# Last step of the hidden units' quantisation on GpSimd, with a new order of the steps

## The diff under test

The last instruction of `hq` moves from VectorE to GpSimd for all sixteen sequences, with a semaphore between the two. ORDER is new from its third line to its end; its last lines are shown, the others are of the same kind and hold the same steps.

```diff
@@ ORDER
...
-    ks.3.1 hc.2.1.0 hc.2.0.3 down.3.1.1 h.2.0 qs.3.1 zn.3.0 z_moments.3.1 h.2.1 hq.2.0 zn.3.1 hc.2.1.1 hc.2.1.2
-    hc.2.1.3 zT.3.0 zT.3.1 hqT.2.0 qc.3.0 hq.2.1 qc.3.1 kc.3.0 kc.3.1 h.2.2 s1.3.0 s1.3.1 s2.3.0 s2.3.1 hqT.2.1
-    p1.3.0 h.2.3 hq.2.2 p2.3.0 vc.3.0 p1T.3.0 hqT.2.2 c2s.3.0 hq.2.3 p1.3.1 a.3.0 ffn.2.0 p2.3.1 s2c.3.0 g.3.0
-    mix.3.0 vc.3.1 p1T.3.1 mixT.3.0 hqT.2.3 c2s.3.1 a.3.1 ffn.2.1 s2c.3.1 g.3.1 quant.3.0 mix.3.1 dT.3.0 mixT.3.1
-    hc.3.0.0 hc.3.0.1 hc.3.0.2 hc.3.0.3 h.3.0 h.3.1 quant.3.1 hq.3.0 dT.3.1 hc.3.1.0 hc.3.1.1 hc.3.1.2 hc.3.1.3
-    hqT.3.0 hq.3.1 h.3.2 hqT.3.1 h.3.3 hq.3.2 hqT.3.2 hq.3.3 hqT.3.3 ffn.3.0 ffn.3.1
...
+    z_moments.3.1 hc.2.0.3 zn.3.0 dT.2.1 hc.2.1.0 hc.2.1.1 hc.2.1.2 h.2.0 zT.3.0 zn.3.1 qc.3.0 h.2.1 hq.2.0 hc.2.1.3
+    kc.3.0 zT.3.1 hqT.2.0 hq.2.1 h.2.2 qc.3.1 kc.3.1 hqT.2.1 h.2.3 hq.2.2 s1.3.0 s2.3.0 s1.3.1 p1.3.0 p2.3.0 hqT.2.2
+    vc.3.0 p1T.3.0 s2.3.1 hq.2.3 p1.3.1 ffn.2.0 p2.3.1 c2s.3.0 vc.3.1 a.3.0 s2c.3.0 g.3.0 p1T.3.1 mix.3.0 mixT.3.0
+    hqT.2.3 c2s.3.1 a.3.1 ffn.2.1 s2c.3.1 quant.3.0 g.3.1 dT.3.0 mix.3.1 mixT.3.1 hc.3.0.0 hc.3.0.1 hc.3.0.2
+    hc.3.0.3 h.3.0 quant.3.1 h.3.1 dT.3.1 hq.3.0 hc.3.1.0 hc.3.1.1 hc.3.1.2 hc.3.1.3 hqT.3.0 h.3.2 hq.3.1 hqT.3.1
+    h.3.3 hq.3.2 hqT.3.2 hq.3.3 ffn.3.0 hqT.3.3 ffn.3.1
@@ semaphores
+        silr_ready = Signal(sem("rounded_hidden_ready"), told("hq"))
@@ GpSimd
+            def quantised_hidden(g, b):
+
+                silr_ready.wait(pool, g, ("hq", b))
+                silq_ready.raised_by(pool.tensor_scalar(silb[:, b % 2, :], sil[:, b, :], MAGIC, 127.0,
+                                                        ALU.subtract, ALU.min))
@@ GpSimd, the table work
-                "z_moments": last_deviations("z_moments"), "s2c": difference, "mixT": last_deviations("mixT")}
+                "z_moments": last_deviations("z_moments"), "hq": quantised_hidden, "s2c": difference, "mixT": last_deviations("mixT")}
@@ VectorE, quantised_hidden
                 token_scales(g, am)
-                fsteps.link(dve, dve.tensor_scalar(sil[:, b, :], sil[:, b, :], am[:, 1, :], MAGIC,
-                                                     ALU.mult, ALU.add))
-                silq_ready.raised_by(dve.tensor_scalar(silb[:, b % 2, :], sil[:, b, :], MAGIC, 127.0,
-                                                       ALU.subtract, ALU.min))
+                silr_ready.raised_by(dve.tensor_scalar(sil[:, b, :], sil[:, b, :], am[:, 1, :], MAGIC,
+                                                       ALU.mult, ALU.add))
                 fsteps.link(dve, dve.tensor_scalar(am[:, 2, :], am[:, 3, :], qscale[:, 1:2], None, ALU.mult))
```

More of the change, by code:

```diff
@@ L158 @@
     warm.0.16 warm.0.17 warm.0.18 warm.0.19 warm.0.20 small.0 tables.0 loads.0 agg.0 norm.0.0 warm.0.21 warm.0.22
[L159 to L217, removed]
@@ L218 @@
-    scores.3.5 sm.3.5.0 zT.2.0 hq.1.0 pk.3.7 wo.2.7 nm.3.5.0 tk.3.6 pT.3.4.0 pT.3.4.1 sm.3.5.1 qc.2.0 hs.2.1.1
-    ss.3.7.1 scores.3.6 hqT.1.0 sm.3.6.0 pv.3.5 xn.2.1.1 pv.3.6 hT.2.1.1 rot.3.7.0 kc.2.0 o.3.4 sm.3.6.1 rot.3.7.1
-    pv.3.7 nm.3.5.1 tq.3.7 hq.1.1 gu.2.1.1.0 gu.2.1.1.1 tk.3.7 nm.3.6.0 pT.3.5.0 pT.3.5.1 gu.2.1.1.2 hqT.1.1
-    scores.3.7 sm.3.7.0 nm.3.6.1 sm.3.7.1 o.3.5 down.2.1.1 s1.2.0 pT.3.6.0 nm.3.7.0 z_moments.2.1 pT.3.6.1 zn.2.1
-    s2.2.0 h.1.2 wo.3.4 p1.2.0 nm.3.7.1 wo.3.5 zT.2.1 p2.2.0 h.1.3 hq.1.2 vc.2.0 o.3.6 p1T.2.0 hs.3.1.0 qc.2.1
@@ L223 @@
-    kc.2.1 pT.3.7.0 pT.3.7.1 wo.3.6 s1.2.1 c2s.2.0 a.2.0 xn.3.1.0 s2.2.1 o.3.7 hqT.1.2 hq.1.3 s2c.2.0 hT.3.1.0
-    p1.2.1 wo.3.7 p2.2.1 hqT.1.3 g.2.0 ffn.1.0 vc.2.1 mix.2.0 p1T.2.1 vs.3.0 hs.3.1.1 c2s.2.1 a.2.1 vs.3.1 xn.3.1.1
-    s2c.2.1 mixT.2.0 gu.3.1.0.0 gu.3.1.0.1 quant.2.0 ks.3.0 hT.3.1.1 g.2.1 mix.2.1 gu.3.1.0.2 gu.3.1.1.0 dT.2.0
-    mixT.2.1 hc.2.0.0 gu.3.1.1.1 qs.3.0 quant.2.1 gu.3.1.1.2 down.3.1.0 hc.2.0.1 z_moments.3.0 hc.2.0.2 dT.2.1
-    ks.3.1 hc.2.1.0 hc.2.0.3 down.3.1.1 h.2.0 qs.3.1 zn.3.0 z_moments.3.1 h.2.1 hq.2.0 zn.3.1 hc.2.1.1 hc.2.1.2
@@ L228 @@
-    hc.2.1.3 zT.3.0 zT.3.1 hqT.2.0 qc.3.0 hq.2.1 qc.3.1 kc.3.0 kc.3.1 h.2.2 s1.3.0 s1.3.1 s2.3.0 s2.3.1 hqT.2.1
-    p1.3.0 h.2.3 hq.2.2 p2.3.0 vc.3.0 p1T.3.0 hqT.2.2 c2s.3.0 hq.2.3 p1.3.1 a.3.0 ffn.2.0 p2.3.1 s2c.3.0 g.3.0
-    mix.3.0 vc.3.1 p1T.3.1 mixT.3.0 hqT.2.3 c2s.3.1 a.3.1 ffn.2.1 s2c.3.1 g.3.1 quant.3.0 mix.3.1 dT.3.0 mixT.3.1
-    hc.3.0.0 hc.3.0.1 hc.3.0.2 hc.3.0.3 h.3.0 h.3.1 quant.3.1 hq.3.0 dT.3.1 hc.3.1.0 hc.3.1.1 hc.3.1.2 hc.3.1.3
-    hqT.3.0 hq.3.1 h.3.2 hqT.3.1 h.3.3 hq.3.2 hqT.3.2 hq.3.3 hqT.3.3 ffn.3.0 ffn.3.1
+    warm.0.23 norm.0.1 yT.0.0.0 warm.0.24 sct.1 sst.1 spk.1 ss.0.0.0 sxn.1 pq.0.0 rot.0.0.0 pk.0.0 ss.0.0.1 ss.0.1.0
@@ new lines @@
+    yT.0.0.1 pq.0.1 rot.0.0.1 rot.0.1.0 pk.0.1 stx.1 pv.0.0 spq.1 pk.0.2 pv.0.1 ss.0.1.1 pq.0.2 rot.0.1.1 tq.0.0
+    sco.1 ss.0.2.0 pq.0.3 tk.0.0 sdw.1 pk.0.3 hank.1 tq.0.1 sct.2 rot.0.2.0 scores.0.0 ss.0.2.1 sm.0.0.0 vprime.1
+    sm.0.0.1 b1.0 nm.0.0.0 rot.0.2.1 nm.0.0.1 tk.0.1 agg.1 pv.0.2 pT.0.0.0 tq.0.2 ss.0.3.0 pv.0.3 tk.0.2 scores.0.1
+    norm.1.0 yT.1.0.0 sm.0.1.0 ss.0.3.1 pT.0.0.1 scores.0.2 pq.1.0 rot.0.3.0 nm.0.1.0 sm.0.1.1 sm.0.2.0 rot.0.3.1
+    spk.2 nm.0.1.1 tq.0.3 o.0.0 pq.1.1 pk.1.0 tk.0.3 sst.2 pT.0.1.0 pT.0.1.1 scores.0.3 ss.1.0.0 sm.0.2.1 o.0.1
@@ new lines @@
+    sxn.2 w1g.0 nm.0.2.0 rot.1.0.0 pT.0.2.0 nm.0.2.1 sm.0.3.0 ss.1.0.1 wo.0.0 sm.0.3.1 ss.1.1.0 nm.0.3.0 wo.0.1
+    tq.1.0 pT.0.2.1 pk.1.1 rot.1.0.1 nm.0.3.1 magnitudes.0 stx.2 hs.0.0.0 rot.1.1.0 o.0.2 xn.0.0.0 spq.2 pT.0.3.0
+    tk.1.0 wo.0.2 hT.0.0.0 pT.0.3.1 rounding.0 gu.0.0.0.0 gu.0.0.0.1 tq.1.1 gu.0.0.0.2 ss.1.1.1 rot.1.1.1 o.0.3
+    down.0.0.0 sco.2 pv.1.0 wo.0.3 sct.3 sdw.2 scores.1.0 yT.0.1.0 sm.1.0.0 hs.0.0.1 norm.1.1 pq.0.4 sm.1.0.1
+    xn.0.0.1 nm.1.0.0 tk.1.1 pk.0.4 hT.0.0.1 pv.1.1 ss.0.4.0 rot.0.4.0 ss.0.4.1 pk.0.5 rot.0.4.1 ss.0.5.0 pq.0.5
@@ new lines @@
+    gu.0.0.1.0 gu.0.0.1.1 vprime.2 gu.0.0.1.2 nm.1.0.1 scores.1.1 sm.1.1.0 sm.1.1.1 down.0.0.1 ss.0.5.1 rot.0.5.0
+    spk.3 yT.0.1.1 nm.1.1.0 nm.1.1.1 yT.1.0.1 tq.0.4 pT.1.0.0 rot.0.5.1 tk.0.4 pq.1.2 pv.0.4 pT.1.0.1 ss.1.2.0
+    scores.0.4 tq.0.5 rot.1.2.0 pk.1.2 o.1.0 hank.2 sm.0.4.0 pT.1.1.0 ss.1.2.1 tk.0.5 pT.1.1.1 sm.0.4.1 rot.1.2.1
+    nm.0.4.0 agg.2 pk.1.3 wo.1.0 pq.1.3 nm.0.4.1 scores.0.5 pv.0.5 ss.1.3.0 tk.1.2 tq.1.2 sm.0.5.0 pq.0.6 o.1.1
+    rot.1.3.0 pT.0.4.0 pv.1.2 pT.0.4.1 ss.1.3.1 scores.1.2 sm.0.5.1 rot.1.3.1 ss.0.6.0 pv.1.3 sm.1.2.0 sm.1.2.1
@@ new lines @@
+    wo.1.1 nm.0.5.0 nm.0.5.1 tq.1.3 o.0.4 hs.1.0.0 sst.3 pk.0.6 nm.1.2.0 pq.0.7 pT.0.5.0 xn.1.0.0 ss.0.6.1 tk.1.3
+    wo.0.4 pT.0.5.1 rot.0.6.0 sxn.3 ss.0.7.0 pv.0.6 hT.1.0.0 pk.0.7 o.0.5 nm.1.2.1 rot.0.6.1 ss.0.7.1 gu.1.0.0.0
+    wo.0.5 gu.1.0.0.1 pT.1.2.0 gu.1.0.0.2 scores.1.3 sm.1.3.0 hs.0.1.0 norm.2.0 down.1.0.0 tq.0.6 nm.1.3.0 pT.1.2.1
+    tk.0.6 rot.0.7.0 yT.1.1.0 pv.0.7 yT.2.0.0 sm.1.3.1 rot.0.7.1 nm.1.3.1 scores.0.6 o.1.2 pq.2.0 xn.0.1.0 pq.2.1
+    sm.0.6.0 pk.2.0 tq.0.7 pv.2.0 ss.2.0.0 pT.1.3.0 stx.3 tk.0.7 rot.2.0.0 taps.0 nm.0.6.0 pT.1.3.1 ss.2.0.1
@@ new lines @@
+    rot.2.0.1 sm.0.6.1 spq.3 vprime.3 o.1.3 tq.2.0 scores.0.7 hT.0.1.0 tk.2.0 nm.0.6.1 sm.0.7.0 sco.3 pT.0.6.0
+    pT.0.6.1 nm.0.7.0 wo.1.2 sm.0.7.1 ss.2.1.0 wo.1.3 scores.2.0 nm.0.7.1 pv.2.1 sm.2.0.0 o.0.6 rot.2.1.0 hs.1.0.1
+    pk.2.1 xn.1.0.1 gu.0.1.0.0 ss.2.1.1 gu.0.1.0.1 pq.1.4 gu.0.1.0.2 ss.1.4.0 hT.1.0.1 pT.0.7.0 rot.2.1.1 pT.0.7.1
+    gu.1.0.1.0 nm.2.0.0 vs.0.0 pk.1.4 tq.2.1 sm.2.0.1 rot.1.4.0 pq.1.5 ss.1.4.1 wo.0.6 o.0.7 rot.1.4.1 tk.2.1
+    gu.1.0.1.1 nm.2.0.1 gu.1.0.1.2 pT.2.0.0 tq.1.4 scores.2.1 ss.1.5.0 wo.0.7 sm.2.1.0 down.0.1.0 sm.2.1.1 sdw.3
@@ new lines @@
+    norm.2.1 tk.1.4 down.1.0.1 hs.0.1.1 pT.2.0.1 pk.1.5 pv.1.4 pv.1.5 nm.2.1.0 o.2.0 rot.1.5.0 yT.1.1.1 nm.2.1.1
+    yT.2.0.1 scores.1.4 ss.1.5.1 ks.0.0 sm.1.4.0 xn.0.1.1 pq.2.2 rot.1.5.1 ss.2.2.0 pT.2.1.0 pT.2.1.1 pk.2.2 qs.0.0
+    rot.2.2.0 pq.2.3 o.2.1 ss.2.2.1 tk.1.5 sm.1.4.1 nm.1.4.0 hT.0.1.1 wo.2.0 wo.2.1 pk.2.3 pq.1.6 tq.1.5 rot.2.2.1
+    hs.2.0.0 nm.1.4.1 gu.0.1.1.0 pT.1.4.0 ss.2.3.0 xn.2.0.0 scores.1.5 pv.2.2 ss.2.3.1 tq.2.2 rot.2.3.0 gu.0.1.1.1
+    hT.2.0.0 gu.0.1.1.2 gu.2.0.0.0 ss.1.6.0 gu.2.0.0.1 gu.2.0.0.2 sm.1.5.0 rot.2.3.1 pq.1.7 down.0.1.1 pk.1.6 tk.2.2
@@ new lines @@
+    pT.1.4.1 sm.1.5.1 nm.1.5.0 pv.2.3 tk.2.3 z_moments.0.0 scores.2.2 o.1.4 ss.1.6.1 tq.2.3 ss.1.7.0 zn.0.0 sm.2.2.0
+    nm.1.5.1 pk.1.7 rot.1.6.0 down.2.0.0 zT.0.0 nm.2.2.0 sm.2.2.1 agg.3 pv.1.6 wo.1.4 pT.1.5.0 qc.0.0 nm.2.2.1
+    pT.1.5.1 kc.0.0 tq.1.6 rot.1.6.1 o.1.5 ss.1.7.1 s1.0.0 pT.2.2.0 rot.1.7.0 scores.2.3 pT.2.2.1 sm.2.3.0 wo.1.5
+    norm.3.0 pv.1.7 tk.1.6 sm.2.3.1 nm.2.3.0 yT.2.1.0 yT.3.0.0 rot.1.7.1 nm.2.3.1 s2.0.0 scores.1.6 p1.0.0 o.2.2
+    p2.0.0 pq.3.0 ss.3.0.0 pT.2.3.0 pT.2.3.1 tk.1.7 vc.0.0 p1T.0.0 tq.1.7 pk.3.0 rot.3.0.0 c2s.0.0 a.0.0 sm.1.6.0
@@ new lines @@
+    pq.3.1 ss.3.0.1 rot.3.0.1 s2c.0.0 nm.1.6.0 ss.3.1.0 sm.1.6.1 o.2.3 scores.1.7 rot.3.1.0 g.0.0 sm.1.7.0 sm.1.7.1
```

(14 more changed lines are left out.)

17 lines of the change are left out of this document (added).

## The computation

```python
def act_quant(x):
    scale = 127.0 / jnp.clip(jnp.max(jnp.abs(x), axis=-1, keepdims=True), 1e-05)
    return jnp.clip(jnp.round(x * scale), -128, 127) / scale

def _L1_ffn_ref(x, w1, conv_w, conv_b, w2):      # x: layer norm of the tokens
    h = bit_linear(x, w1)                        # 128 -> 512, quantised inputs and weights
    h = depthwise_conv1d(h.transpose(0, 2, 1), conv_w, conv_b)
    h = h.transpose(0, 2, 1)
    h = jax.nn.silu(h)
    return bit_linear(h, w2)                     # 512 -> 128: act_quant(h) is what the change touches
```

## The kernel as it stood

| | before |
|---|---|
| median of 3 runs | 527.35 us (525.64 to 527.47) |
| the profiled execution's own time | 529.08 us |
| its span in the profile | 527.3 us |
| TensorE busy | 488.3 us, 93% |
| VectorE busy | 448.2 us, 85% |
| ScalarE busy | 381.6 us, 72% |
| GpSimd busy | 300.0 us, 57% |
| chain of waits, by engine | TensorE 60%, VectorE 21%, ScalarE 8%, GpSimd 5%, issue 4% |

### Profiler output for the unedited kernel

One profiled execution on the slowest core, in us unless ns is written; L12 is line 12 of the kernel. 1 busy time (PEld: TensorE's weight loads), 2 busy tenths in 40 slices (PEclk: granted clock), 3 DMA queues, 4 the chain that ended last, 5 costly groups with the idle time before them and its releaser, 6 DMA issues.

```text
span 527.3 us, 10762 instructions
## 1 busy us (share of the span) xinstructions
PE 488.3 (93%) x3518; PEld 361.1 (68%) x3520; DVE 448.2 (85%) x1253; ACT 381.6 (72%) x1073; POOL 300.0 (57%) x320
## 2 busy tenths in 40 slices
PE   8887999999999999999999999999999999976764
...
DVE  2579989998989888799878999999989978899686
...
POOL 2049665777986975786795456758944942110100
...
DMA packets 10882, 11.29 MB, mean 21 GB/s; under 512 B 535, under 2 KB 9931, under 8 KB 10700
## 3 DMA queue, kind: packets, MB, share of 16 engines
...
...
## 4 chain that ended last, share of the span: by engine, by line
PE 60%; DVE 21%; ACT 8%; POOL 5%; issue 4%; DMA 1%; DVEq 0%; POOLq 0%; ACTq 0%
PE bank L1486 19%; PE bank L1478 11%; PE bank L1495 8%; PE bank L1552 5%; PE bank L1570 5%; PE bank L1603 4%; POOL rnorm L744 2%; DVE hconv L1201 2%; POOL qk L755 2%; PE bank L1547 2%; DVE hconv L1199 2%; PE bank L1440 1%; ACT prob L1292 1%; PE bank L1590 1%; PE bank L1435 1%
## 5 line engine op out<-in xcount | busy, mean ns | idle before, releaser
L744 POOL TENSOR_TENSOR rnorm<-ssqc,minus_half 128x8 f32<-128x8 f32 x64 | 108.1, 1689 | 5.3
L1486 PE MATMUL bank<-late_weights,yT 128*128 128x512 f32 x192 | 99.5, 614 | 0.2
L1292 ACT ACTIVATE prob<-bank,nmax 128x128 f32<-128x128 f32 x256 | 90.7, 383 | 7.4 <-DVE nmax L1050 7.1
L755 POOL TENSOR_TENSOR qk<-t_cos,rnorm 128x512 f32<-128x512 f32 x64 | 66.6, 1042 | 42.5 <-issue 37.7
L765 POOL TENSOR_TENSOR prob<-prob,rinv 128x512 f32<-128x512 f32 x64 | 67.1, 1052 | 21.0 <-DVE rinv L1058 21.0
L1292 ACT ACTIVATION_READ_ACCUMULATOR prob<-bank,nmax 128x1 f32 x256 | 57.0, 223 | 0.0
L1277 ACT ACTIVATE sq<-bank 128x512 f32<-128x512 f32 x64 | 38.5, 616 | 12.7 <-PE bank L1486 11.6
L1044 DVE TENSOR_TENSOR t_cos<-t_cos,t_sin 128x512 f32<-128x512 f32 x64 | 45.8, 715 | 2.2
L1603 PE MATMUL bank<-zT,w1g 128*128 128x256 f32 (+1 forms) x192 | 46.6, 381 | 0.1
L1050 DVE TENSOR_REDUCE nmax<-bank 128x4 f32<-128x512 f32 x64 | 43.1, 678 | 3.9 <-PE bank L1552 3.8
L1021 DVE TENSOR_REDUCE ssq<-sq 128x8 f32<-128x512 f32 x64 | 42.8, 674 | 2.3 <-ACT sq L1277 2.1
...
## 6 DMA issues: line engine op xcount, KB each, us to landing
...
```

Source lines behind the costliest of these rows:

```text
L744: rnorm_ready.raised_by(pool.tensor_tensor(rnorm[:, p, heads], ssqc[:, p, heads], minus_half[:, 0:HEADS], ALU.pow))
L755: qk_ready.raised_by(pool.tensor_tensor(qk[:, p, part, :].rearrange("p (h d) -> p h d", h=HEADS), t_cos[:, p, part, :].rearrange("p (h d) ...
L1292: ins = act.activation(prob[:, p, s, h, :], banks.of(g, ("sim", i, s))[:, h * 128:h * 128 + 128], ACT.Exp, bias=nmax[:, p, HALF * s + h:HA ...
L1486: ins = pe.matmul(bk.of(g, name)[0:rows, 0:cols], lhsT, rhs, start=(n == 0), stop=(n == len(pairs) - 1))
```

## Expected

It took TensorE as nearly saturated for most of the run and VectorE as carrying the chain from 460 us. 0.7 + 0.8 + 0.9 - 0.5 = 1.9 us off 527.35, plus half a microsecond for order, gave 525.0 us, range 519.5 to 529.5.

## Timing with the edit

Change in run time: +2.7%.

| | before | after |
|---|---|---|
| median | 526.5 us (525.53 to 527.47, 4 runs) | 541.39 us (538.27 to 544.54, 4 runs) |
| ratio to before, 95% interval | | 1.0273 [1.0235, 1.0311] |
| the profiled execution's own time / its span | 529.08 / 527.3 us | 538.27 / 536.3 us |
| TensorE busy | 488.3 us | 485.1 us |
| VectorE busy | 448.2 us | 447.7 us |

The kernel is 2.7% slower. These are lines of the page after: busy time, the slices, the chain by engine, and the costliest groups that bear on the change (columns as on every page: shapes and count, busy us, mean ns of one, idle before and its releaser).

What follows compares the result with a forecast made beforehand.

Steps and rivals of the forecast that it cites:

- The size of the step: Last hq instruction on GpSimd: about 0.9 us taken, from 0.524 for setting such a tile and 1.052 for a two-operand product.
- A VectorE saving there is mostly slack: Saturated stretch, 360 to 420 us: TensorE busy 58.13 of 60 us, VectorE 54.67, so relieving VectorE gains little.
- a gain of 0.7 us from two steps in group 2: Batches 0 and 1 of group 2: removed VectorE instruction costs the chain 0.04 + 0.31 us each; 0.7 us saved.
- one of 0.8 from two steps in group 3: Batches 1 and 2 of group 3, on the chain at the end: 0.8 us saved, at 0.35 to 0.44 each.
- a loss of 0.5 for the last one: Very last step, at the end: moved from 0.44 us on VectorE to about 0.9 on GpSimd, 0.5 us lost.
- The first of the two savings: Group 3, batches 1 and 2 at the end: one of two removed VectorE instructions, 0.35 to 0.44 us each.
- a gain of 0.9 us from the output matmuls of the last chunk's first part: Tail: chunk 0's output matmuls go ahead of the last turn, so half of 16 matmuls of 1.76 us, 0.9 us, leave.
- 0.5 for the rest: Rest of the new order: half a microsecond of gain added, which no row supports firmly.
- The way to the other side: Groups 0 and 1: eight moved steps hold up GpSimd's queue, 0.5 to 1 us each; about 530.5 us; slower given 0.16.

## Looking back

### Why the prediction was wrong

Forecast were 525.0 us, 0.3% faster, in a range of 519.5 to 529.5; measured were 541.4, 2.7% slower.

**The main cause.** The subtract-and-limit step of one sequence takes GpSimd 1.92 us where VectorE took 0.43, and TensorE, which takes its instructions in order and is nearly saturated in the middle of the run, waits for what it writes. With the new order and the step put back on VectorE the kernel took 524.2 us instead of 541.4. With the step on GpSimd but on 64 of the 512 columns (0.43 us, same queue, same waits) it took 527.05; with the limit left out (1.49 us) 536.54. TensorE's waits for the step were 4.0 us in all with the order alone, 14.0 with the move, 5.9 with 64 columns.

**The size of the step was wrong.** The prediction took 0.9 us, between a memset of the same tile on GpSimd (0.52) and a product of two tiles (1.05). It took 1.92: a step with one tile, two constants and a bf16 output is slower here than the product of two f32 tiles. Neither neighbour had its form, and the bracket between them was not one. The nearest row of the same operation, 128x8 in 0.28 us, told of the fixed part alone. The Trainium skill (GPSIMD Engine Reference, 2.1 Instruction dispatch) gives about 2.5 cycles an element as the floor with two inputs, by which 512 columns at the page's 1.2 GHz would be 1.07 us, an estimate. The 1.05 us of the product agree with it. For one input the Trainium skill (GPSIMD Engine Reference, 4.1 Engine selection) says roughly line rate. The 1.92 us of this trace do not agree with that, so the measurement decides.

**"A VectorE saving there is mostly slack", so the middle was left out of the sum.** That was right of the saving: with the step on 64 columns VectorE was rid of it sixteen times, and the kernel was no faster than with the order alone (527.05 against 524.23 us). It missed the cost. TensorE has little idle time there and cannot take another step first, so it pays for an input that comes late. With the step on GpSimd in groups 0 and 1 alone the kernel took 536.1 us, 11.8 above the order alone; with groups 2 and 3 alone 527.3, 3.1 above. One place is 5.4 us by itself: VectorE had rounded at 324.9 us, GpSimd came to it at 326.9, ended at 328.9, and TensorE stood 3.53 us instead of 0.86. Behind it TensorE's granted clock was 0.50, its 1.2 GHz, until 334.5 us, against 1.00 with the order alone, so up to 2.8 of the next 5.6 us of its work were lost as well, an estimate. Not every step was late: of the eight in the middle three made TensorE's matmuls wait, 3.53, 0.23 and 1.26 us.

**The end of the run.** Forecast was a gain of 0.7 us from two steps in group 2, one of 0.8 from two steps in group 3, and a loss of 0.5 for the last one. In group 2 VectorE's roundings lie 11.9 us apart from the first to the fourth, against 10.8 with the order alone. In group 3 the traces say more; there the end loses 3 us against the order alone. The first of the two savings came: VectorE's next rounding followed after 1.75 us instead of 2.22. The second did not: the rounding behind it followed after 4.31 us instead of 2.21. The turn of the last sequence's hidden units stands behind the turn of the second one's quantised tile in TensorE's order, and so behind GpSimd; the largest-magnitude step that needs it began late. VectorE's timeline of the changed kernel:

```profile
524.18 0.48 DVE L1217 TENSOR_SCALAR gated<-gated,amax 128x512 f32<-128x512 f32 x1
524.58 0.21 DVE L1219 TENSOR_SCALAR amax<-amax,qscale 128x1 f32<-128x1 f32 x1
527.38 0.69 DVE L1214 TENSOR_REDUCE amax<-gated 128x1 f32<-128x512 f32 x1 [2.59 <-ACT gated L1374]
```

VectorE, the engine that was to be relieved, stands idle 2.59 us there. The prediction had counted its savings as if its next input were there already. The rest is the last step itself, 1.92 us instead of 0.43.

**The order.** Forecast was a gain of 0.9 us from the output matmuls of the last chunk's first part and 0.5 for the rest. The order alone took 524.23 us, 0.45% faster (0.13 to 0.77%), about 2 us, but the 0.9 us are not among them. The end of the chain with the order alone:

```profile
517.28 0.61 PE bank L1478 x4
517.89 0.73 issue
518.63 1.03 PE bank L1495 x8
```

Behind the last turn, the 0.73 us ("issue" is a wait whose cause the profile does not name) and the 1.03 us for eight matmuls are 1.76 us, and the sixteen of before took 1.76 us as well. By its times the wait is for ScalarE, which copies the last turned tile from 517.93 to 518.53 us; before, the eight matmuls of the first part ran during that copy. From the last sequence's rounding to the end of the program both traces have 6.3 us. So the sign of the order's effect was right, but its named reason was not, and the agreement in size is luck. Where the 2 us come from is not shown; what TensorE can have lost to the lower clock at most, span times what the mean granted clock lacks to 1.00, is 15.7 us instead of 19.4, an estimate, which would be enough for it.

**The way to the other side** was named rightly in part: a moved step in GpSimd's queue that holds up what is behind it, sized at 0.5 to 1 us for each of eight steps, 530.5 us in all. The traces show it: TensorE waited 2.8 us in all for probability products, against none with the order alone and 1.1 with the step on 64 columns. The larger part was not in it, that TensorE waits for the moved step's own output, 10.0 us more than with the order alone, and that the clock fell behind such a pause; the kernel took 541.4. In the order of before the move cost 9 us (536.1), so up to 8 of the 17 us come only with the new order. TensorE's waits grow by 10 to 11 us in either; what it can have lost to the lower clock at most, reckoned in the same way, grows by 8 us in the new order and by about 1 in the old one. Which steps of the order do that is open.
